# A graph layer on one core: a second column tile per block, and segment sums added up in PSUM

## The chip, the cores and the metric

The kernel runs on one core of one Trainium2 chip. The metric is the device time of an execution in microseconds (us); below is better. The engines' names here: TensorE is PE, VectorE DVE, ScalarE ACT, GpSimd POOL, SyncE SP.

## The reference, cut to what matters

```python
# x: 12500 x 128, edges: 212500 x 128, all float32; dst is sorted
msg = relu(concat([x[src], edge_attr]) @ W_msg + b_msg)      # one row per edge
summed = segment_sum(msg, dst, 12500); counts = segment_sum(1, dst, 12500)
mean_msg = summed / max(counts, 1)
h = concat([x, mean_msg]) @ W_upd + b_upd
h = relu(layernorm(h) * gamma + beta + x)
out = layernorm(x + h)                                        # one row per node
```

## The kernel before, in words

**Tiling.** The edges are cut into 104 blocks of 2048, a block into 4 groups (quarters) of 4 tiles of 128 edges. The nodes are cut into tiles of 120; block b also updates node tile b - 2 (`LAG`). The product `y = x @ W_msg[:128] + b` is made once for all nodes and stored in DRAM (`y_rows`); after that each edge only needs its row of y.

**A group, in the order of the engines.** POOL gathers y rows for a tile with one indirect DMA (L520) into one of 8 ring slots `rows`. PE multiplies the edges' features with the lower half of `W_msg` into a PSUM bank (`edge_products`, L622). DVE adds the gathered rows to it and writes `msg` (L1035). ACT applies the relu (L447). DVE compares the targets with a range to get a one-hot of 48 columns per tile (`make_onehot`, L859). PE multiplies messages and one-hot for the sums (L630), and a matrix of ones and the one-hot for the counts (L634), into one of two PSUM banks. DVE adds that bank to a window of a ring of four node segments in SBUF (`accumulate`, L872); where the window lies is read from a list into registers (`bases_of`, four values a block).

**The column tile.** The last tile of each block (`COLUMN_TILE`, of 16) isn't gathered by POOL. A transposed copy of x lies in SBUF, a node a column. DVE and ACT copy the 128 columns that the next block's last tile needs, one 4-byte column per instruction (DVE L1000, ACT L436), 64 each, 16 in each quarter of a block. Each copy takes its source address from a register; a list of addresses arrives by DMA (`column_list`), and `register_values` (L299) loads 16 of them at once with one instruction of the engine's sequencer. PE then makes that tile's product with the upper half of `W_msg` (L624), for which it needs all columns before the fourth quarter. So POOL has 15 gathers a block.

**The update of a node tile** is spread over a block's quarters on DVE: `first` (roll the overlap of one segment into the next, L923) in quarter 1, `second` (mean, product with `W_upd`, first statistics, L941 to L914) in quarter 2, `third` (normalise, gamma, beta, relu, second statistics; it also clears a segment, L968) and `fourth` (second normalisation, L980) in quarter 3. ACT gives the two square roots (`square_root`, L424), in quarters 2 and 3, ahead of that quarter's column copies. PE makes the update's three products (L653 to L655) in quarter 2.

**What sets the order.** Every engine has one program order, written out by hand, and semaphores join them. DVE's quarter s is: one-hot; (quarter 1: `first`); wait for PE's product and for the gather; message addition; register load and 16 copies; accumulation of the group before; `second` or `third` and `fourth`. ACT's quarter is: wait for the message, relu, (square root), register load, 16 copies. Blocks 6 to 101 run in a loop of four blocks (`Fori`, L487 on ACT, L1086 on DVE). SP issues the transfers: `fetch` brings a block's edges, a node tile and the next list, and stores finished rows.

Of the kernel before, what the change touches and what calls it, by code (L numbers as in the profile page):

```python
# [29 lines left out]
P = 128  # L30
# [15 lines left out]
COLUMN_TILE = TILES - 1  # L46
DVE_COLUMNS = 64
ACT_COLUMNS = P - DVE_COLUMNS
# [26 lines left out]
def graph_layer(nc, xT, x_rows, edgesT, src_tiles, dst_tiles, dst_rows, w_msg, b_msg, w_upd, b_upd, gamma, beta,  # L75
# [8 lines left out]
    SEG = NT + WINDOW  # L84
    assert (NB - 2 - LISTED) % QUAD == 0 and LISTED % 2 == 0
# [6 lines left out]
    columns_dram = nc.dram_tensor("columns_of_blocks", [NB, P], I32).ap()  # L92

    with ExitStack() as ctx:
# [11 lines left out]
        onehot = sb("onehot", [P, GROUPS, GROUP, WINDOW])  # L106
# [55 lines left out]

        ring = carve(2 * SEGMENTS * SEG).rearrange("p (a n) -> p a n", a=2)
        turned_x = carve(2 * P).rearrange("p (a n) -> p a n", a=2)
        turned_at = [2 * SEGMENTS * SEG + half * P for half in range(2)]
        column_f = carve(NB)
        column_i = carve(P).bitcast(I32)
        column_at = carve(2 * P).bitcast(I32).rearrange("p (a n) -> p a n", a=2)
        places = carve(1 + GROUPS * NB).bitcast(I32)
        y_out = acc[:, 1, COLS - STAGED:COLS].rearrange("p (k n) -> p k n", k=YRING)  # L170
# [21 lines left out]
        hp = banks[:, 6:8, :]  # L192

# [18 lines left out]
        acc_zeroed = sem("acc_zeroed")  # L212
# [20 lines left out]
        acc_done = sem("acc_done")  # L233
# [32 lines left out]
        STEPS = 13  # L266
# [20 lines left out]
        def segment(t):  # L287

            return slice(t % SEGMENTS * SEG, t % SEGMENTS * SEG + SEG)

        def products_of(half):
            return [(hp[0:NT, half, 0:F], hp[0:NT, half, F:2 * F], hp[0:NT, half, 2 * F:2 * F + 1])]

        def products_of_last():
            return [(hp[0:NT, 0, t * F:(t + 1) * F], hp[0:NT, 1, t * F:(t + 1) * F],
                     hp[0:NT, 0, REST * F + t:REST * F + t + 1]) for t in range(REST)]
# [18 lines left out]
        def _(sp):  # L315
# [27 lines left out]
            def fetch(i, half, stores=True, lists=True):  # L343
# [11 lines left out]
                if lists:  # L355

                    sp.wait_ge(dve_columns, GROUPS * (b - LISTED) + 1)
                    sp.wait_ge(act_columns, GROUPS * (b - LISTED) + 1)
                    column_list(b + 1, 1 - half)
# [6 lines left out]
            fetch(2, 1, lists=False)  # L366
            sp.wait_ge(columns_out, 16)
            column_list(LISTED, 0)
            with sp.Fori(0, QUADS) as k:
                for q in range(QUAD):  # L370
                    fetch(LISTED // 2 + 2 * k + q // 2, q % 2)
            fetch(NB // 2 - 1, 0, lists=False)
# [34 lines left out]
        def _(act):  # L407
# [5 lines left out]
            def zero(columns):  # L413
                act.activation(columns, zeros[:, :].to_broadcast([P, columns.shape[1]]), ACT.Copy).then_inc(acc_zeroed, 1)

# [11 lines left out]
            def columns(i, half, s):  # L427

                slot = 1 - half
                each = ACT_COLUMNS // GROUPS  # L430
                at = DVE_COLUMNS + s * each
                values = register_values(mybir.EngineType.Activation, column_at[0:1, slot, at:at + each],
                                         COLUMN_BASE, COLUMN_BASE + 4 * (n_nodes - 1))
                for e, value in enumerate(values):
                    to = turned_at[slot] + at + e + COLS
# [4 lines left out]
            def relu(i, half, updates=True, ahead=False):  # L440
                b = block_of(i, half)
                if ahead:
# [11 lines left out]
            zero(ring[:, :, :].rearrange("p a n -> p (a n)"))  # L454
# [27 lines left out]
            relu(1, 0)  # L482
            relu(1, 1)
            relu(2, 0)
            act.nop().then_inc(act_columns, 1)
            relu(2, 1, ahead=True)
            with act.Fori(0, QUADS) as k:  # L487
                for q in range(QUAD):
                    relu(LISTED // 2 + 2 * k + q // 2, q % 2, ahead=True)
            relu(NB // 2 - 1, 0)  # L490
            relu(NB // 2 - 1, 1)
# [18 lines left out]
        def _(pool):  # L510
# [77 lines left out]
        def _(pe):  # L588
# [24 lines left out]
            def edge_products(s, edges, early=None, turned=None):  # L613


                for j in range(GROUP):
                    tile = GROUP * s + j
                    x_cols = early_turned[early][:, j * P:(j + 1) * P] if early is not None else None
                    if turned is not None and tile == COLUMN_TILE:
                        x_cols = turned  # L620
# [17 lines left out]
            def sum_group(group, s, first=False):  # L638

                bank = s % 2  # L640
                pe.wait_ge(relu_done, group + 1)
                pe.wait_ge(onehot_ready, group + 1)
# [15 lines left out]
            def update_tile(n, half, seg, landed_at):  # L658
# [536 lines left out]
```

## Time and profile before

| | us |
|---|---|
| median of 3 runs | 2001.32 (2001.31 to 2002.0) |
| the profiled execution | 2006.81 |
| its span in the trace | 2005.0 |

| engine | busy us | share of the span |
|---|---|---|
| PE, matmul | 1594.3 | 80% |
| PE, weight load | 1549.3 | 77% |
| DVE | 1396.6 | 70% |
| ACT | 946.0 | 47% |
| POOL | 1501.9 | 75% |

Busy time counts the work of an engine itself. The time in which its sequencer loads registers, waits or branches is idle time of the engine in these figures; in a profile's row the sequencer's own instructions carry a q behind the engine's name (ACTq). "Idle before" a group names what released the engine; "issue" is said where it waited for nothing that the trace shows.

### The profile page before, as it was taken

What the parts mean: (1) busy time and instruction counts of PE and PEld (TensorE: products, weight loads), DVE (VectorE), ACT (ScalarE), POOL (GpSimd) and SP (SyncE); (2) the same over time, 40 slices, a digit from 0 to 9 for tenths busy, and PEclk for the clock granted to TensorE, in tenths of its full rate; (3) what the DMA queues carried; (4) which work ended last, traced back from release to release, by engine and by line L of the source; (5) the groups of instructions that cost most, each with busy time, mean ns of one, the idle gap of its engine ahead of it and who ended that gap; (6) DMA issues with size and microseconds to landing.
All of it is one profiled execution on the core that took longest, in us unless ns stands there. A gap on an engine that the chain in (4) does not pass through costs nothing.

```text
span 2005.0 us, 45381 instructions
## 1 busy us (share of the span) xinstructions
PE 1594.3 (80%) x9490; PEld 1549.3 (77%) x9490; DVE 1396.6 (70%) x9280; ACT 946.0 (47%) x6845; POOL 1501.9 (75%) x1575
## 2 busy tenths in 40 slices
PE   6989767777879777878878779878777887788776
PEld 5879767777878777878878779777777877788776
DVE  4467777767767667767767767667667667767674
ACT  1235555445455454454445444545545544545541
POOL 7777777777777777777777777777777777777773
PEclk8965677766555666555556655556666556556565
DMA  9744344434434334344344344343343343343341
GB/s 295 237 140 124 107 127 126 124 106 127 125 106 127 120 109 126 108 123 126 105 126 124 105 128 122 106 127 123 106 128 122 107 127 109 122 127 115 114 123 42
DMA packets 127598, 250.11 MB, mean 125 GB/s; under 512 B 46056, under 2 KB 85282, under 8 KB 113890
## 3 DMA queue, kind: packets, MB, share of 16 engines
q1 hardware_dynamic: 75337, 141.59, 21.3%
q0 software_dynamic: 50048, 102.60, 19.0%
q10 hardware_dynamic: 1921, 3.43, 0.6%
q14 instruction: 280, 2.29, 0.4%
q8 instruction: 12, 0.20, 0.0%
HBM read 234.43 MB, written 13.06 MB: 123 GB/s over the span
## 4 chain that ended last, share of the span: by engine, by line
POOL 72%; issue 23%; PE 2%; DVE 1%; DMA 1%; ACT 0%; POOLq 0%; SPq 0%; DVEq 0%
POOL rows L520 72%; PE banks L598 1%; DMA acc<-xT 1%; DVE acc L772 0%; DMA y_rows<-acc 0%; PE banks L624 0%; PE banks L622 0%; DMA rows<-y_rows,src_idx 0%; PE banks L609 0%; DVE most L788 0%; DVE least L786 0%; PE banks L653 0%; PE banks L630 0%; ACT rows L419 0%; DVE stats L909 0%
## 5 line engine op out<-in xcount | busy, mean ns | idle before, releaser
L520 POOL DMA_INDIRECT rows<-y_rows,src_idx x1468 | 1406.6, 958 | 447.7 <-issue 447.7
L630 PEld LDWEIGHTS banks<-onehot,msg 128*128 128x128 f32 x3328 | 667.4, 297 | 416.4 <-issue 273.7
L630 PE MATMUL banks<-onehot,msg 128*128 128x48 f32 x3328 | 684.0, 372 | 374.4 <-ACT msg L447 367.6
L622 PE MATMUL banks<-wm,edge_buf 128*128 128x128 f32 x3328 | 756.0, 397 | 0.0
L436 ACT ACTIVATE acc<-acc 128x4 uint8 x6208 | 633.4, 190 | 218.6 <-issue 215.6
L622 PEld LDWEIGHTS banks<-wm,edge_buf 128*128 128x128 f32 x3328 | 659.9, 293 | 0.0
L1000 DVE COPY acc<-acc 128x4 uint8 x6208 | 505.3, 197 | 183.6 <-issue 183.4
L447 ACT ACTIVATE msg<-msg 128x512 f32<-128x512 f32 x416 | 258.9, 622 | 278.0 <-DVE msg L1035 243.4
L1035 DVE TENSOR_TENSOR msg<-banks,rows 128x512 f32<-128x512 f32 x404 | 277.3, 686 | 149.8 <-DMA rows<-y_rows,src_idx 126.6
L424 ACT ACTIVATE stdev<-moments,eps 120x1 f32<-120x1 f32 (+1 forms) x206 | 60.7, 294 | 511.3 <-DVE moments L914 508.1
L859 DVE TENSOR_TENSOR onehot<-iota_f,dst_rel 128x192 f32<-128x192 f32 x416 | 146.4, 352 | 109.9 <-issue 106.1
L634 PEld LDWEIGHTS banks<-onehot,ones 128*128 128x128 bf16 x1664 | 161.1, 150 | 0.0
L634 PE MATMUL banks<-onehot,ones 128*128 128x48 bf16 x1664 | 138.3, 211 | 0.0
L872 DVE TENSOR_TENSOR acc<-acc,banks 128x96 f32 x416 | 103.5, 249 | 19.2 <-PE banks L634 16.2
L653 PE MATMUL banks<-wu,xT_buf 128*120 128x128 f32 x204 | 77.4, 483 | 0.0
L654 PE MATMUL banks<-wu,acc 128*120 128x128 f32 x210 | 66.3, 420 | 0.0
L909 DVE BATCH_NORM_STATS2 stats<-hid 120x6 f32<-120x128 f32 x204 | 60.0, 294 | 7.1
L520 POOL DMA_INDIRECT rows<-y_rows,first_idx x48 | 47.6, 992 | 14.9 <-issue 14.9
L920 DVE RECIPROCAL rstd<-stdev 120x1 f32<-120x1 f32 (+1 forms) x206 | 32.6, 158 | 37.3 <-ACT stdev L424 36.9
L624 PE MATMUL banks<-wm,acc 128*128 128x128 f32 x194 | 56.6, 391 | 0.0
L654 PEld LDWEIGHTS banks<-wu,acc 128*120 128x120 f32 x210 | 56.1, 322 | 0.0
L655 PEld LDWEIGHTS banks<-ident,acc 128*120 128x120 f32 x210 | 56.1, 322 | 0.0
(90 smaller groups left out, 721.4 us busy)
## 6 DMA issues: line engine op xcount, KB each, us to landing
edge_buf<-edgesT SPq DMA_DIRECT2D x104, 1024.0 KB
rows<-y_rows,src_idx POOLq DMA_INDIRECT x1468
acc<-xT SPq DMA_DIRECT2D x25, 256.0 KB, 6.5
y_rows<-acc SPq DMA_DIRECT2D x25, 256.0 KB, 5.2
xT_buf<-xT SPq DMA_DIRECT2D x102, 60.0 KB
x_buf<-x_rows SPq DMA_DIRECT2D x102, 60.0 KB
out<-out_buf SPq DMA_DIRECT2D x102, 60.0 KB
acc<-columns_of_blocks SPq DMA_DIRECT2D x97, 0.5 KB
```

Source lines behind the costliest of these rows:

```text
L436: ins = act.activation(x_bytes[:, 4 * to:4 * to + 4], x_bytes[:, bass.ds(value - COLUMN_BASE, 4)], ACT.Copy)
L447: act.activation(msg[:, s, :], msg[:, s, :], ACT.Relu).then_inc(relu_done, 1)
L520: pool.indirect_dma_start(into[:, j * F:(j + 1) * F], None, table, bass.IndirectOffsetOnAxis(ap=indices[:, tile:tile + 1].bitcast(U32), ax ...
L622: last = pe.matmul(z, edges[:, tile * P:(tile + 1) * P], wm[:, 1, :], start=True, stop=x_cols is None)
L630: pe.matmul(bank_sum, msg[:, s, j * F:(j + 1) * F], hot[:, j, :], start=(first and j == 0), stop=(final and j == GROUP - 1), skip_group_ch ...
L634: last = pe.matmul(bank_count, ones[:, :], hot[:, j, :].bitcast(BF16)[:, 1::2], start=(first and j == 0), stop=(final and j == GROUP - 1), ...
L653: pe.matmul(own, x_t(t), wu[:, 0, :], start=True, stop=True, skip_group_check=True)
L654: pe.matmul(summed, total(t), wu[:, 1, :], start=True, stop=True, skip_group_check=True)
L859: dve.tensor_tensor(onehot[:, s, :, :], iota_f[:, 0:WINDOW].unsqueeze(1).to_broadcast([P, GROUP, WINDOW]), dst_rel[:, b, s, :].unsqueeze(2 ...
L872: dve.tensor_tensor(ring[:, :, bass.ds(base, WINDOW)], ring[:, :, bass.ds(base, WINDOW)], sums[:, s % 2, 0:2 * WINDOW].rearrange("p (a w) ...
L1000: ins = dve.tensor_copy(x_bytes[:, 4 * to:4 * to + 4], x_bytes[:, bass.ds(value - COLUMN_BASE, 4)])
L1035: dve.tensor_tensor(msg[:, s, :], zp[:, s, :], rows[:, slot, :], ALU.add).then_inc(added[slot], 1)
```

## The change

A second tile of each block is taken from columns: `COLUMN_TILES` is 2, the last two tiles, so 256 columns a block, 112 on DVE and 144 on ACT, and 14 gathers on POOL. Each quarter's share is copied in two chunks, 16 and 12 on DVE, 20 and 16 on ACT, each with a register load of its own. A chunk's load is issued behind the copies of the chunk before, and the first of a quarter behind the last of the quarter before; the list's place in SBUF changes.

The four segments move from SBUF into four PSUM banks. PE adds each group's sums into its place there, with an address from a register (four values loaded per block by PE), and the counts with 32 columns of ones; `accumulate` is gone. A segment is copied to SBUF by ACT (`copy_segment`, 128 x 336) behind the relu of quarter 1, and DVE's `first`, now in quarter 2 ahead of the message addition, adds the overlap of the last one. DVE makes one one-hot a block for all 16 tiles (768 columns a partition) instead of four, and `fourth` moves to quarter 0 of the next block, behind its copies. ACT's roots stand ahead of its copies, as before. SP brings the first list ahead of `fetch(2, 1)`.

```diff
-COLUMN_TILE = TILES - 1
-DVE_COLUMNS = 64
+COLUMN_TILES = 2
+COLUMNS = COLUMN_TILES * P
+DVE_CHUNKS = (16, 12)
+ACT_CHUNKS = (20, 16)
+DVE_COLUMNS = GROUPS * sum(DVE_CHUNKS)
@@ ACT
-            def columns(i, half, s):
-                values = register_values(mybir.EngineType.Activation, column_at[0:1, slot, at:at + each], ...)
+            def copy_segment(i, half, bank, before):
+                b = block_of(i, half)
+                act.wait_ge(sums_ready, GROUPS * b)
+                if before:
+                    act.wait_ge(upd_step, STEPS * (b - 3) + 1)
+                act.activation(seg_sums[:, half, :, :].rearrange("p a n -> p (a n)"), banks[:, bank, 0:2 * SEG], ACT.Copy)\
+                   .then_inc(seg_copied, 1)
                 if ahead:
-                    act.wait_ge(columns_in[1 - half], 16 * (i + half - LISTED // 2 + 1))
+                    values = load_columns(slot, at, ACT_CHUNKS[0])
                 for s in range(GROUPS):
+                    if s == GROUPS - 1 and listed:
+                        act.wait_ge(columns_in[half], 16 * (i + 2 - LISTED // 2))
                     act.wait_ge(added[GROUPS * half + s], i + 1)
                     act.activation(msg[:, s, :], msg[:, s, :], ACT.Relu).then_inc(relu_done, 1)
+                    if s == 1 and updates:
+                        copy_segment(i, half, bank, before)
                     if s >= 2 and updates:
                         square_root(b - LAG, s - 2)
                     if ahead:
-                        columns(i, half, s)
+                        for k, many in enumerate(ACT_CHUNKS):
+                            copy_columns(slot, at, values)
+                            at += many
+                            if k + 1 < len(ACT_CHUNKS) or s + 1 < GROUPS:
+                                values = load_columns(slot, at, ACT_CHUNKS[(k + 1) % len(ACT_CHUNKS)])
@@ POOL
-                        tiles = min(tiles, GROUP - 1)
+                        tiles = min(tiles, GROUP - COLUMN_TILES)
@@ PE
-                if not first:
-                    pe.wait_ge(acc_done, group - 1)
-                window_sums(sums[:, bank, 0:WINDOW], sums[:, bank, WINDOW:2 * WINDOW], s, onehot[:, s, :, :])\
-                    .then_inc(sums_ready, 1)
+                for j in range(GROUP):
+                    pe.matmul(seg_places[:, bass.ds(place, WINDOW)], msg[:, s, j * F:(j + 1) * F],
+                              onehot[:, half, GROUP * s + j, :], start=False, stop=(j == GROUP - 1), skip_group_check=True)
+                for j in range(GROUP):
+                    last = pe.matmul(seg_places[0:COUNTED, bass.ds(place + SEG, WINDOW)], ones[:, 0:COUNTED],
+                                     onehot[:, half, GROUP * s + j, :].bitcast(BF16)[:, 1::2],
+                                     start=False, stop=(j == GROUP - 1), skip_group_check=True)
+                last.then_inc(sums_ready, 1)
@@ DVE, run_block
-                bases = bases_of(GROUPS * b - 1, GROUPS)
+                make_onehot(i, half)
+                if ahead:
+                    values = load_columns(slot_next, at, DVE_CHUNKS[0])
                 for s in range(GROUPS):
-                    make_onehot(i, half, s)
-                    if s == 1 and updates:
-                        dve.wait_ge(acc_done, GROUPS * b)
+                    if s == 2 and updates:
                         first()
...
                     if ahead:
-                        columns(i, half, s)
-                    accumulate(group - 1, (s - 1) % GROUPS, bases[s])
+                        for k, many in enumerate(DVE_CHUNKS):
+                            copy_columns(slot_next, at, values)
+                            at += many
+                            if k + 1 < len(DVE_CHUNKS) or s + 1 < GROUPS:
+                                values = load_columns(slot_next, at, DVE_CHUNKS[(k + 1) % len(DVE_CHUNKS)])
+                    if s == 0 and updates and before:
+                            fourth(out_stored[1 - half], 16 * (i + half - 2))
                     if s == 2 and updates:
                         second(node_in[half], 32 * i)
                     if s == 3 and updates:
                         third()
-                            fourth(out_stored[half], 16 * (i - 1))
```

## Rows read from the trace of the kernel before

**Rows 1.** The page, part 4: shares of the chain that ended last.
```profile
POOL 72%; issue 23%; PE 2%; DVE 1%; DMA 1%; ACT 0%; POOLq 0%; SPq 0%; DVEq 0%
```

**Rows 2.** Groups, 203-1935 us: line, shapes, count | busy us, mean ns | idle before, releaser.
```profile
L520 POOL DMA_INDIRECT rows<-y_rows,src_idx x1372 | 1313.8, 958 | 418.4 <-issue 418.4
...
L1000 DVE COPY acc<-acc 128x4 uint8 x5885 | 479.3, 197 | 174.7 <-issue 174.6
```

**Rows 3.** DVE in order of time: start us, us, what, [idle before <-releaser].
```profile
1006.12 0.35 DVE L980 TENSOR_SCALAR out_buf<-hid,moments,rstd 120x128 f32<-120x128 f32 x1
...
1047.72 0.41 DVE L859 TENSOR_TENSOR onehot<-iota_f,dst_rel 128x192 f32<-128x192 f32 x1 [3.71 <-issue]
...
1064.26 0.35 DVE L980 TENSOR_SCALAR out_buf<-hid,moments,rstd 120x128 f32<-120x128 f32 x1
1064.93 0.36 DVE L859 TENSOR_TENSOR onehot<-iota_f,dst_rel 128x192 f32<-128x192 f32 x1 [0.32 <-issue]
...
1066.52 1.25 DVE L1000 COPY acc<-acc 128x4 uint8 x16 [0.60 <-issue]
1067.68 0.24 DVE L872 TENSOR_TENSOR acc<-acc,banks 128x96 f32 x1
1067.85 0.34 DVE L859 TENSOR_TENSOR onehot<-iota_f,dst_rel 128x192 f32<-128x192 f32 x1
...
1071.63 0.69 DVE L1035 TENSOR_TENSOR msg<-banks,rows 128x512 f32<-128x512 f32 x1 [0.61 <-DMA rows<-y_rows,src_idx]
1072.80 1.40 DVE L1000 COPY acc<-acc 128x4 uint8 x16 [0.48 <-issue]
...
1074.28 0.28 DVE L941 TENSOR_TENSOR xbeta<-x_buf,beta_b 120x128 f32<-120x128 f32 x1
...
1075.84 0.18 DVE L914 BATCH_NORM_AGGREGATE moments<-stats 120x2 f32<-120x6 f32 x1
...
1078.87 0.16 DVE L920 RECIPROCAL rstd<-stdev 120x1 f32<-120x1 f32 x1
...
1080.78 0.18 DVE L914 BATCH_NORM_AGGREGATE moments<-stats 120x2 f32<-120x6 f32 x1
1081.32 0.17 DVE L920 RECIPROCAL rstd<-stdev 120x1 f32<-120x1 f32 x1 [0.36 <-ACT stdev L424]
1081.52 0.38 DVE L980 TENSOR_SCALAR out_buf<-hid,moments,rstd 120x128 f32<-120x128 f32 x1
```

**Rows 4.** ACT in order of time, 1005.5 to 1009 us.
```profile
1005.59 0.29 ACT L424 ACTIVATE stdev<-moments,eps 120x1 f32<-120x1 f32 x1 [1.87 <-DVE moments L914]
1006.67 1.64 ACT L436 ACTIVATE acc<-acc 128x4 uint8 x16 [0.78 <-issue]
1008.21 0.61 ACT L447 ACTIVATE msg<-msg 128x512 f32<-128x512 f32 x1
```

**Rows 5.** Sequencers' instructions of a line: duration ns min/median/max, first and last start us.
```profile
L299 DVEq TENSOR_LOAD <-acc x493: 313/1099/1301, 61.7 to 1986.9; - x165
L299 ACTq TENSOR_LOAD <-acc x388: 1004/1020/1224, 133.3 to 1952.7; - x194
...
L299 DVEq TENSOR_LOAD <-acc x1: 356/356/356, 1006.3 to 1006.3; - x1
...
L496 ACTq TENSOR_LOAD <-violation x1: 283/283/283, 1999.5 to 1999.5; - x1
...
L446 ACTq ALU_OP  x1: 35/35/35, 1007.2 to 1007.2; - x1
...
L487 ACTq COMPARE_BRANCH  x1: 45/45/45, 1045.0 to 1045.0; - x1
L487 ACTq FUSED_REGOPS  x1: 59/59/59, 1048.6 to 1048.6; - x1
```

**Rows 6.** Waits, 203 to 1935 us: us in total, times, longest.
```profile
ACT stdev L424 <- DVE moments L914: 451.6, 182, 3.3
```

**Rows 7.** Busy time by stretch: PE, PEld, DVE, ACT, POOL, PE's clock, DMA, GB/s.
```profile
203.00:1935.00 1732.00, 1380.10 (x8095) 1341.65 (x8096) 1237.00 (x8551) 865.11 (x6424) 1313.61 (x1372) 0.60 0.39 119
```

More of the change, by code:

```diff
@@ L285, in block_of, with products_of, seg_bank @@
             return 2 * i + half
[L287 to L296, printed above, removed]
+        def products_of(bank):
+            return [(banks[0:NT, bank, 0:F], banks[0:NT, bank, F:2 * F], banks[0:NT, bank, 2 * F:2 * F + 1])]
+        def seg_bank(t):
+            return 4 + t % SEGMENTS
         def register_values(eng, ap, least, most):
@@ L371, in _ @@
                     fetch(LISTED // 2 + 2 * k + q // 2, q % 2)
-            fetch(NB // 2 - 1, 0, lists=False)
+            fetch(NB // 2 - 1, 0)
             fetch(NB // 2 - 1, 1, lists=False)
@@ L715, in _ @@
             pe.wait_ge(column_f_made, 1)
-            pe.matmul(hp[0:NB, 0, 0:P], column_f, ident[:, :], start=True, stop=True,
-                      skip_group_check=True).then_inc(columns_turned, 1)
-            run_block(2, 0, seg=segment(2))
-            run_block(2, 1, seg=segment(3))
+            for c in range(COLUMN_TILES):
+                last = pe.matmul(banks[0:NB, c, 0:P], column_f[:, c, :], ident[:, :], start=True, stop=True,
+                                 skip_group_check=True)
@@ L966, in third @@
                     did(dve.scalar_tensor_tensor(r, r, 0.0, x_t, ALU.max, ALU.add))
[L967 to L970 removed]
+                    if zeroed is not None:
+                        zero_segments(zeroed, zeroed + 1)
                     moments_of(1)
@@ L985, in update_steps, with update_tile @@
                 return first, second, third, fourth
-            def update_tile(n, slot, segs, stats_sems, stats_at, at_node=None):
-                return update_steps(n, 1, slot, x_buf[:, slot, :, :], xbeta, hid, out_buf[:, slot, :, :],
-                                    segs, stats_sems, stats_at, at_node)
-            def columns(i, half, s):
-                slot = 1 - half
-                each = DVE_COLUMNS // GROUPS
-                at = s * each
-                values = register_values(mybir.EngineType.DVE, column_at[0:1, slot, at:at + each],
-                                         COLUMN_BASE, COLUMN_BASE + 4 * (n_nodes - 1))
+            def update_tile(n, slot, bank, roll, stats_sems, stats_at, zeroed=None, done_before=0):
+                return update_steps(n, 1, bank, x_buf[:, slot, :, :], xbeta, hid, out_buf[:, slot, :, :],
+                                    roll, stats_sems, stats_at, zeroed, done_before)
@@ L1005, in run_block, with roll @@
                 b = block_of(i, half)
+                slot_next = 1 - half
                 if updates:
-                    first, second, third, fourth = update_tile(b - LAG, half, [segment(seg), segment(seg + 1)],
-                                                               stats_ready[2 * half:2 * half + 2], i)
-                bases = bases_of(GROUPS * b - 1, GROUPS)
+                    def roll():
+                        dve.wait_ge(seg_copied, b - LAG + 1)
+                        if not before:
+                            return dve.nop()
+                        return add_overflow(seg_sums[:, half, :, :], seg_sums[:, 1 - half, :, :])
+                    first, second, third, _ = update_tile(b - LAG, half, bank, roll, stats_ready[2 * half:2 * half + 2], i,
+                                                          zeroed=bank - 4)
@@ L1010, in run_block @@
+                if updates and before:
+                    _, _, _, fourth = update_tile(b - LAG - 1, 1 - half, bank, None,
+                                                  stats_ready[2 * (1 - half):2 * (1 - half) + 2], i + half - 1,
+                                                  done_before=STEPS - 2)
+                at = 0
+                make_onehot(i, half)
+                if ahead:
+                    values = load_columns(slot_next, at, DVE_CHUNKS[0])
                 for s in range(GROUPS):
@@ L1141, in _ @@
                     t = m - 1
-                    first, second, third, fourth = update_tile(t + UPDATES, 0, [], g_stats, m, t * NT)
+                    first, second, third, fourth = update_tile(
+                        t + UPDATES, 0, 6, lambda: dve.tensor_copy(sums_now[:, :, :], acc[:, :, bass.ds(t * NT, NT)]),
+                        g_stats, m)
                     first()
```

293 lines of the change are left out of this document (149 added, 144 removed).

## The prediction

> **What bounds the kernel now.** I read the shares of the page first, then the chain that ended last, the costliest groups, the waits of the steady part, and last one block on VectorE (DVE) and ScalarE (ACT) in order of time.
>
> The chain is GpSimd (POOL) for 72% of the span and "issue" for 23% [rows 1]. The reader is to see that these are one thing: 1372 indirect gathers of the steady part take 1313.8 us, and before each the engine spends its own issue time, 418.4 us in all, with no other releaser [rows 2]. That is 1732.2 / 1372 = 1.263 us a gather. A block has 15 gathers, 18.94 us; four blocks on DVE, from one out_buf instruction to the fourth after it, take 1081.52 - 1006.12 = 75.40, or 18.85 us a block [rows 3]. POOL sets the pace and waits for nobody.
>
> The second thing to see is how close DVE stands behind it. The block from 1064.26 to 1081.52 took 17.26 us with one wait for a gather (0.61), so DVE's own need is 16.65 us. Once in four blocks the loop's branch adds idle time before the one-hot: 3.71 us where 0.32 is usual [rows 3]; 3.39 / 4 = 0.85. DVE needs 17.5 of 18.85 us. ACT has room: it waits 451.6 us for moments alone in the 92 blocks [rows 6], 4.9 us a block.
>
> The third is what a register load costs. The sequencer's load of 16 values takes 1.10 us on DVE and 1.02 on ACT; of 4 values 0.356; of one value 0.283 [rows 5]. Between 4 and 16 that is 0.062 us a value, so I estimate 0.85 for 12 values and 1.27 for 20 on ACT. The engine goes on with what is queued while its sequencer loads. How far ahead it gets is seen on ACT: the 16 copies start at 1006.67, 0.096 us apart (next instruction at 1008.21), yet the sequencer is at the next quarter's register operation (L446) at 1007.2, when about 6 have started [rows 4, 5]. So some 10 copies, 0.95 us, can hide a load that stands behind them.
>
> **The change part by part.**
>
> *Gathers.* One of 15 goes, in 97 blocks: POOL's need falls from 18.94 to 14 x 1.263 = 17.68 us. This is the whole gain on offer, some 1.2 us a block, and it arrives only if nothing else needs more.
>
> *DVE copies.* 112 a block instead of 64. Sixteen take 1067.68 - 1066.52 = 1.16 us [rows 3], 0.0725 each: 48 x 0.0725 = +3.48 us.
>
> *DVE loads.* Today four loads stand behind a message addition and show as 174.6 / 92 = 1.90 us idle ahead of the copies [rows 2], and the load of bases as 0.32 [rows 3]; 2.22 together. After: two loads a quarter. The one of 12 values runs while the 0.69 us addition and 16 copies drain: 0.1 us idle. The one of 16 values for the next quarter is issued behind 12 copies. It is queued in front of the next addition, the roll, `second` and `fourth`, and the sequencer is only some 0.5 us ahead of the engine there; 1.10 + 0.15 for the semaphores that follow - 0.5 = 0.75 us idle, three times a block (the last quarter issues none). At the block's start one load lies under the wide one-hot: 0.3. Sum 0.4 + 2.25 + 0.3 = 2.95, so +0.7. Bounds: idle 0 if the loads are hidden wholly; 7 x 1.17 (the addition-to-copy distance 1071.63 to 1072.80, nothing hidden [rows 3]) = 8.2. I take 2.95, the value that the lookahead seen on ACT gives.
>
> *DVE, what goes.* Four accumulations, 0.17 each in pitch (1067.68 to 1067.85): -0.68. Four one-hots of 0.36 less 0.09 overlap become one over 768 columns. 192 columns take 0.36 and 512 of an addition 0.69 [rows 3], about 0.001 a column, so 0.36 + 0.59 = 0.95, 0.86 with overlap: -0.2. The 0.36 us wait for the second square root (1081.32) is gone since `fourth` comes a quarter later: -0.36. The memset of a segment keeps its size but goes to PSUM, which no memset here shows: 0, and at most 0.24 either way, what the nearest instruction that touches PSUM takes in all (L872, 1067.68).
> DVE's need: 16.65 + 3.48 + 0.7 - 0.68 - 0.2 - 0.36 = 19.6, with the loop's branch 20.4 us.
>
> *ACT.* 144 copies x 0.096 = 13.8; four relus of 0.61 less 0.09 of overlap, 2.1; two square roots 0.4; the new segment copy between the 0.29 of the root and the 0.61 of 512 columns [rows 4], nearer the latter by size, 0.45 less overlap, 0.37. Idle behind loads: 1.02 + 0.05 against 0.95 + 0.096, next to nothing, 0.05; 20 values and a semaphore, 1.27 + 0.1 against the same, 0.35. Four of each: 1.6. Sum 18.3. Its branch holds the sequencer from 1045.0 to 1048.6 [rows 5]; 3.5 less 0.95 of queue, over four, 0.65. ACT's need: 18.95 us. Bound below 16.7 + 0.65, if no load shows; above, all eight loads bare, 16.7 + 9.2 + 0.65 = 26.5.
> Of how many instructions wait in ACT's queue the rows show 10 unstarted ones. The Trainium skill (Advanced Engine Details and Errata, "Engine Queue Depths") gives ScalarE and VectorE a queue of 8. By 8, each load would be hidden for 0.19 us less, ACT would need 20.4 and the kernel some 22 us a block, near 2300 us, the third rival's case.
>
> *The hand-overs.* ACT copies the segment, DVE rolls it, adds the message, copies 28 columns with two loads, does `second` (1074.28 to 1076.02, 1.74 us [rows 3]) and ACT takes the root *ahead* of its copies. From the end of the segment copy: 0.15 + 3.45 + 1.74 = 5.35 to the moments; root 0.35; then DVE's next quarter and `third` (2.8 + 2.1 and 0.15 of waits, 5.05, 1078.87 to 1080.96 being `third`) give the second moments at 10.4; root 0.35; 36 copies with loads 3.85; relu 0.53, copies 3.85; relu 0.53, segment copy 0.45: 19.95 us. So the ring DVE-ACT turns in 20.0 us, just above DVE's 19.6; with the branches (both engines' stalls lie beside each other) +0.8: **20.8 us a block**.
>
> *PE, sums into PSUM.* The wait for DVE's accumulation goes, a product of two passes and a register load of 4 values (0.36) come. PE is busy 1380 us of 1732 at clock 0.60 [rows 7], 15.0 us a block; at 1.2 GHz (0.5) throughout 18.0, plus 0.6: under 20.8, so 0. The list's transfer moved ahead of `fetch(2, 1)` and SP's waits for columns have a block of time: 0.
> "Aligned loads": the lists of before already start at multiples of four values, and a load's 0.356 for four against 1.10 for 16 is what four such pieces cost. I count no gain.
>
> **Sum.** 97 blocks have copies (6208 / 64). (20.8 - 18.85) x 97 = +189. In the last two blocks gathers are no longer late: -5. The profiled execution took 2006.8 us (span 2005.0); 2006.8 + 189 - 5 = 2190.8. It lies 5.5 above the median 2001.3, so 2185 for the median.
>
> **Rivals.**
> *Loads hidden (faster).* One mechanism: the load idle on DVE. If the sequencer is further ahead, or loads from the new list addresses are short, the 2.95 us go and DVE needs 16.65 + 0.85 = 17.5, ACT 17.4, POOL's 17.68 rules again: 97 x (18.85 - 17.9) = -92, about 1910 us. It decides from the point where the idle falls below 1.0 us a block. For it: copies run from a queue 10 deep. Against: on DVE a load of 16 shows 0.48 us idle even behind a 0.69 us addition (1072.80).
> *PE carries the block.* The loads half hidden, PE at 0.5 clock with 18.6 us: about 1970 to 2050 us, either sign. For it: PE is the busiest engine by the page. Against: it idles 20% and waits for relus.
> *More than I count.* The ring DVE-ACT with loads nearly bare, 22 to 24 us a block: 2300 to 2500 us. For it: the bare price of a load, and a loop body on ACT twice as long. Against: the lookahead in [rows 4, 5].
>
> **How the numbers follow.** Forecast (slower, 2100 to 2270) 0.58; loads hidden 0.20; PE or a tie 0.10 (half of it faster, 0.02 same); more than I count 0.12. Time 2185. The range 1915 to 2270 leaves out about 0.08 below and 0.10 above; the likeliest case's own is 2100 to 2270. A measurement of this kernel can tell 0.2%, 4 us. Faster 0.25, same 0.03, slower 0.72.
>
> **What would show it.** POOL's gathers with idle time released by DVE's additions instead of "issue" alone; DVE's copies at 0.0725 and ACT's at 0.096 a piece; a load of 12 near 0.85 and of 20 near 1.27; 0.75 us of DVE idle behind the second group of copies in three quarters; blocks of 20 to 21 us. A period near 17.7 us with POOL never idle would prove me wrong, and so would loads far under these durations.

## The result, and the profile after

The changed kernel takes 2216.43 us in the median of 4 runs (2214.93 to 2217.68), the kernel before 2001.66 us (2001.31 to 2005.11) beside it: a ratio of 1.107, 95% interval 1.105 to 1.109. It is slower by 215 us; 2185 were forecast, in a range of 1915 to 2270. The profiled execution took 2215.5 us (span 2213.6), that of before 2006.8.

The page, part 4, of the kernel after: shares of the chain that ended last.

```profile
PE 48%; DVE 21%; ACT 20%; issue 7%; ACTq 2%; DMA 1%; DVEq 1%; POOL 0%; SPq 0%; POOLq 0%
```

POOL, 72% of the chain before [rows 1], is gone from it. What stands there instead is three engines that release one another: a ring. The page, part 5, of after shows the groups that the forecast priced.

```profile
L541 POOL DMA_INDIRECT rows<-y_rows,src_idx x1371 | 1298.4, 947 | 733.9 <-issue 390.2
L436 ACT ACTIVATE acc<-acc 128x4 uint8 x13968 | 1390.4, 190 | 5.6 <-issue 5.5
...
L1004 DVE COPY acc<-acc 128x4 uint8 x10864 | 883.5, 199 | 23.1 <-issue 3.3
...
L898 DVE TENSOR_TENSOR acc<-iota_f,dst_rel 128x768 f32<-128x768 f32 x104 | 99.8, 959 | 73.3 <-issue 70.9
```

Over the whole execution the 1468 gathers of before are now 1371, 97 fewer. The mean one takes about as long as before (947 ns against 958 in [rows 2]). POOL is idle for 733.9 us, of which 390.2 are its own issue; the rest it waits for others. The waits of after from 203 to 2140 us (us in total, times, longest) say for whom.

```profile
PE banks L668 <- ACT msg L460: 349.3, 186, 5.6
POOL rows L541 <- DVE msg L1055: 340.6, 92, 6.6
ACT stdev L426 <- DVE moments L935: 180.0, 185, 1.8
ACT msg L460 <- issue: 143.5, 370, 3.2
DVE acc L1008 <- ACT acc L446: 71.1, 92, 1.0
DVE acc L898 <- issue: 70.9, 23, 3.4
DVE xbeta L949 <- issue: 63.7, 93, 1.0
DVE msg L1055 <- PE banks L645: 58.1, 90, 0.9
DVE rstd L941 <- issue: 55.1, 92, 0.7
```

POOL waits for DVE's message addition, once a block, 3.7 us. DVE waits for ACT's segment copy (L1008 is the roll), ACT for DVE's moments, PE for ACT's relu, and DVE for a product of PE, 90 times. The last is the one the forecast did not have. The rows of DVE in order of time (start us, us, what, [idle before <-releaser]) give the pace and the place of each:

```profile
994.62 0.35 DVE L986 TENSOR_SCALAR out_buf<-hid,moments,rstd 120x128 f32<-120x128 f32 x1
...
1051.42 0.69 DVE L1055 TENSOR_TENSOR msg<-banks,rows 128x512 f32<-128x512 f32 x1 [0.43 <-issue]
1052.03 2.27 DVE L1004 COPY acc<-acc 128x4 uint8 x28
1054.91 0.16 DVE L941 RECIPROCAL rstd<-stdev 120x1 f32<-120x1 f32 x1 [0.61 <-issue]
...
1059.36 0.26 DVE L1008 TENSOR_TENSOR acc<-acc 128x96 f32<-128x96 f32 x1 [0.97 <-ACT acc L446]
...
1062.94 0.29 DVE L949 TENSOR_TENSOR xbeta<-x_buf,beta_b 120x128 f32<-120x128 f32 x1 [0.56 <-issue]
...
1064.58 0.18 DVE L935 BATCH_NORM_AGGREGATE moments<-stats 120x2 f32<-120x6 f32 x1
1065.59 0.69 DVE L1055 TENSOR_TENSOR msg<-banks,rows 128x512 f32<-128x512 f32 x1 [0.83 <-PE banks L645]
...
1070.13 0.18 DVE L935 BATCH_NORM_AGGREGATE moments<-stats 120x2 f32<-120x6 f32 x1
1073.54 0.96 DVE L898 TENSOR_TENSOR acc<-iota_f,dst_rel 128x768 f32<-128x768 f32 x1 [3.22 <-issue]
...
1078.82 0.35 DVE L986 TENSOR_SCALAR out_buf<-hid,moments,rstd 120x128 f32<-120x128 f32 x1
```

Four blocks from out_buf to out_buf take 1078.82 - 994.62 = 84.20 us, where before they took 75.40 [rows 3]. Over the 91 blocks between the out_buf instructions at 217.44 and 2125.24 us the mean is 20.96 us, against 18.85: 97 x 2.11 = 205 of the 209 us between the two profiled executions. ACT in the same stretch, the partner of DVE in the ring:

```profile
1058.36 0.63 ACT L460 ACTIVATE msg<-msg 128x512 f32<-128x512 f32 x1 [0.19 <-issue]
1058.89 0.43 ACT L446 ACTIVATE acc<-banks 128x336 f32<-128x336 f32 x1
...
1064.79 0.29 ACT L426 ACTIVATE stdev<-moments,eps 120x1 f32<-120x1 f32 x1 [1.18 <-DVE moments L935]
...
1070.35 0.29 ACT L426 ACTIVATE stdev<-moments,eps 120x1 f32<-120x1 f32 x1 [0.63 <-DVE moments L935]
1070.55 3.58 ACT L436 ACTIVATE acc<-acc 128x4 uint8 x36
1077.14 0.63 ACT L460 ACTIVATE msg<-msg 128x512 f32<-128x512 f32 x1 [3.01 <-issue]
...
1082.00 0.43 ACT L446 ACTIVATE acc<-banks 128x336 f32<-128x336 f32 x1
```

From one segment copy to the next, 1082.00 - 1058.89 = 23.11 us, with the loop's branch in it; in the three other blocks of a turn it is 20.3. Next comes the part of the ring that the forecast missed, PE's; it is called PE's limb from here on. Quarters and messages are counted from 0, so message 3 is the block's last; the relu of quarter 1 is the second of the block. PE in order of time:

```profile
1059.12 1.94 PE L668 MATMUL banks<-acc,msg 128*128 128x48 f32 x8
1060.99 0.34 PE L672 MATMUL banks<-acc,ones 128*32 128x48 bf16 x4
1061.26 0.78 PE L681 MATMUL banks<-wu,xT_buf 128*120 128x128 f32 x2
...
1062.54 1.63 PE L643 MATMUL banks<-wm,edge_buf 128*128 128x128 f32 x6
1063.96 0.63 PE L645 MATMUL banks<-wm,acc 128*128 128x128 f32 x2
1064.39 0.63 PE L643 MATMUL banks<-wm,edge_buf 128*128 128x128 f32 x2
1064.81 0.64 PE L645 MATMUL banks<-wm,acc 128*128 128x128 f32 x2
```

The second relu of the block ends at 1058.99. PE then does, without a gap, the sum of group 1 (L668, L672), the update's products (L681 to L683) and quarter 3's edge products with both column tiles (L645, the turned columns of x), until 1065.45; message 3 follows at 1065.59. DVE had finished its moments at 1064.76. From the start of the segment copy (1058.89) to message 3 are 6.70 us, and 6.70 is the median of the blocks too.

The register loads of L304 in after (duration ns min/median/max):

```profile
L304 DVEq TENSOR_LOAD <-acc x776: 842/1048/1372, 131.7 to 2156.7; - x194
L304 ACTq TENSOR_LOAD <-acc x776: 1005/1196/1483, 131.8 to 2161.5; - x194
L304 PEldq TENSOR_LOAD <-acc x105: 313/332/1084, 59.6 to 2190.4; - x105
```

Two sizes lie in each of the first two rows: single loads take 0.84 to 0.86 us for 12 values and 1.10 for 16 on DVE, 1.02 for 16 and 1.25 for 20 on ACT.

### The profile page after: what moved, and what is told of

It is laid out like the page before. It is cut to its first block, busy times and chain, and to the rows that moved or that the text cites. A ratio compares the mean times of both kernels' runs of the same rounds, so it can differ in the third digit from the quotient of the medians.

```text
span 2213.6 us, 57644 instructions
## 1 busy us (share of the span) xinstructions
PE 1796.4 (81%) x9686; PEld 1656.6 (75%) x9687; DVE 1661.5 (75%) x13212; ACT 1720.6 (78%) x14707; POOL 1393.6 (63%) x1478
## 3 DMA queue, kind: packets, MB, share of 16 engines
q1 hardware_dynamic: 75339, 141.70, 18.6%
## 4 chain that ended last, share of the span: by engine, by line
PE 48%; DVE 21%; ACT 20%; issue 7%; ACTq 2%; DMA 1%; DVEq 1%; POOL 0%; SPq 0%; POOLq 0%
PE banks L643 17%; PE banks L668 17%; ACT acc L436 15%; DVE acc L1004 10%; PE banks L645 4%; DVE msg L1055 3%; PE banks L681 3%; ACT msg L460 3%; PE banks L672 2%; ACTq L304 2%; PE banks L682 2%; DVE hid L970 2%; DVE banks L905 2%; ACT stdev L426 1%; DVE hid L965 1%
## 5 line engine op out<-in xcount | busy, mean ns | idle before, releaser
L541 POOL DMA_INDIRECT rows<-y_rows,src_idx x1371 | 1298.4, 947 | 733.9 <-issue 390.2
L436 ACT ACTIVATE acc<-acc 128x4 uint8 x13968 | 1390.4, 190 | 5.6 <-issue 5.5
L668 PE MATMUL banks<-acc,msg 128*128 128x48 f32 x3328 | 714.8, 383 | 378.4 <-ACT msg L460 370.1
L668 PEld LDWEIGHTS banks<-acc,msg 128*128 128x128 f32 x3328 | 675.3, 301 | 455.4 <-issue 455.3
L1004 DVE COPY acc<-acc 128x4 uint8 x10864 | 883.5, 199 | 23.1 <-issue 3.3
L643 PEld LDWEIGHTS banks<-wm,edge_buf 128*128 128x128 f32 x3328 | 677.1, 295 | 19.5 <-issue 1.3
L1055 DVE TENSOR_TENSOR msg<-banks,rows 128x512 f32<-128x512 f32 x404 | 278.3, 689 | 124.5 <-PE banks L645 60.6
L898 DVE TENSOR_TENSOR acc<-iota_f,dst_rel 128x768 f32<-128x768 f32 x104 | 99.8, 959 | 73.3 <-issue 70.9
L672 PE MATMUL banks<-acc,ones 128*32 128x48 bf16 x1664 | 136.3, 210 | 0.0
L645 PE MATMUL banks<-wm,acc 128*128 128x128 f32 x388 | 118.1, 406 | 0.0
L672 PEld LDWEIGHTS banks<-acc,ones 128*32 128x32 bf16 x1664 | 82.0, 108 | 33.8
L645 PEld LDWEIGHTS banks<-wm,acc 128*128 128x128 f32 x388 | 102.9, 324 | 0.0
L1008 DVE TENSOR_TENSOR acc<-acc 128x96 f32<-128x96 f32 x104 | 27.1, 260 | 79.2 <-ACT acc L446 78.3
L681 PE MATMUL banks<-wu,xT_buf 128*120 128x128 f32 x204 | 79.5, 493 | 0.0
```

The lines of the kernel that those rows point to most:

```text
L541: pool.indirect_dma_start(into[:, j * F:(j + 1) * F], None, table, bass.IndirectOffsetOnAxis(ap=indices[:, tile:tile + 1].bitcast(U32), ax ...
L643: last = pe.matmul(z, edges[:, tile * P:(tile + 1) * P], wm[:, 1, :], start=True, stop=x_cols is None)
L645: last = pe.matmul(z, x_cols, wm[:, 0, :], start=False, stop=True)
L668: pe.matmul(seg_places[:, bass.ds(place, WINDOW)], msg[:, s, j * F:(j + 1) * F], onehot[:, half, GROUP * s + j, :], start=False, stop=(j = ...
L672: last = pe.matmul(seg_places[0:COUNTED, bass.ds(place + SEG, WINDOW)], ones[:, 0:COUNTED], onehot[:, half, GROUP * s + j, :].bitcast(BF16 ...
L681: pe.matmul(own, x_t(t), wu[:, 0, :], start=True, stop=True, skip_group_check=True)
```

## The experiments

Theory A throughout: the columns cost DVE and ACT so much that these two, chained by segment copy, moments and roots, set the block. B, with a wording of its own in each run: something else does (PE, or an engine by itself). In runs 5 to 8, A2 is theory A with PE's limb in the ring, and A3 says that DVE's own program alone sets the block. Each ratio is against the kernel before as run beside it on the same chip. The medians of before in these series lie between 1996.4 and 1999.9 us, against 2001.7 beside after, so the differences from after given below in us can be off by some 5 us.

**1. What was on offer.** The kernel before, without its 15th gather (that tile's rows stay what they were in the ring slot, and DVE's wait counts one gather less):

```diff
-    tiles = min(tiles, GROUP - 1)
+    tiles = min(tiles, GROUP - 2)
```

> The kernel before, with the 15th gather of blocks 6 to 102 left out (that tile adds old rows), nothing copied in its place: the gain on offer from 14 gathers. Theory A (in the changed kernel the ring of DVE and ACT, made of column copies and register loads, sets the block): here DVE needs 17.5 and POOL 17.7 us a block, so about 17.9 and 1905 us. Theory B (PE sets the block of the changed kernel): PE needs some 18.6 us already here, so about 1980 us.

1919.98 us, ratio 0.961 (0.957 to 0.965). The page's chain is no longer POOL's:

```profile
PE 51%; DVE 21%; ACT 12%; issue 8%; ACTq 4%; DVEq 3%; DMA 1%; SPq 0%; POOLq 0%
```

A gather less, paid for with nothing, is worth 4%. A block takes 17.98 us, so even then other engines are in the way before POOL's 17.68 is reached: the time lies 15 us above theory A's and 60 below B's.

**2. After without columns.** All 256 copies and their loads are left out, and the turned tiles read other columns:

```diff
-    for e, value in enumerate(values):
-        ins = dve.tensor_copy(x_bytes[...], x_bytes[:, bass.ds(value - COLUMN_BASE, 4)])
-    ins.then_inc(dve_columns, 1)
+    dve.nop().then_inc(dve_columns, 1)        # the same on ACT
```

> The changed kernel without any of its 256 column copies and their register loads (the two tiles are multiplied from the first columns of x instead). Same work for PE and POOL. A: POOL's 14 gathers rule, 17.7 us a block, about 1885 to 1900 us. B: PE has all its work, so still 20 us a block or more, over 2120 us.

1902.15 us in a single run (before 1996.37). POOL is back with 74% of the chain and "issue" with 23%. Everything else that the change brings (sums into PSUM, PE's second turned tile, the segment copy) fits under POOL's gathers: 17.8 us a block. PE by itself as the cause of the slowdown is refuted: with the same products it would carry the block here too.

**3. One column tile.** After with the columns of before:

```diff
-COLUMN_TILES = 2
+COLUMN_TILES = 1
-DVE_CHUNKS = (16, 12)
-ACT_CHUNKS = (20, 16)
+DVE_CHUNKS = (16,)
+ACT_CHUNKS = (16,)
```

> The changed kernel with one column tile: 16 copies a quarter on each engine, one register load each, issued behind the copies; sums in PSUM, wide one-hot, segment copy and late fourth as changed. A: ring and DVE fall below POOL's 18.85 us, about 2000 us, no change against before. B: PE loses one product of a block only (0.6 us): about 2150 us.

2009.82 us, ratio 1.005 (1.002 to 1.008). So all of the 10.7% but half a per cent comes with the second tile. The other parts of the change bring nothing where POOL sets the pace. Of the half per cent, POOL's gathers being 1.266 us apart instead of 1.263 make 1468 x 0.003 = 4 us; the rest was not located.

**4. Copies without loads.** The 256 copies stay and read fixed addresses, so the loads are left out:

```diff
-    return register_values(mybir.EngineType.DVE, column_at[0:1, slot, at:at + many], ...)
+    return range(many)                        # the same on ACT
```

> The changed kernel with all 256 copies, but from fixed addresses: the sixteen register loads a block are left out (wrong columns are copied). A: the ring loses three times 0.4 us on ACT and some 0.95 us on DVE, 2.1 us of 21.0, so 18.9 us a block, about 2010 us (DVE alone 16.7 + 0.9). B: unchanged, about 2200 us.

2090.11 us in a single run, where theory A said 2010 and B 2200. The loads are worth 126 us, 1.3 us a block, and not the 2.1 that A gave them; some 90 of the 215 us stay without them. In this trace message 3 still starts 6.70 us after the segment copy, waiting for PE in 86 blocks, although DVE's moments come at 5.4 instead of 6.0. This miss showed the limb: DVE's part of the ring was shortened, and PE's took over.

**5. PE's limb, shortened.** After without the products that count the edges of a segment (the counts are then zero):

```diff
-    for j in range(GROUP):
-        last = pe.matmul(seg_places[0:COUNTED, bass.ds(place + SEG, WINDOW)], ones[:, 0:COUNTED], ...)
```

> The changed kernel without the four products of ones and one-hot per group (the counts of the segments are left out, 0.3 to 0.4 us of PE a group at the clock granted). After the first runs theory A2 says: the ring of hand-overs DVE-ACT sets the block, and PE's part from a relu to the next product is a side branch of it about as long as DVE's: 0.3 to 0.6 us a block less, 30 to 60 us, 2155 to 2185. B (PE's own work sets the block, as its 48% of the chain would say): 4 x 0.35 = 1.4 us a block, 135 us or more, under 2080.

2173.31 us, ratio 1.087 (1.080 to 1.094): 43 us less than after, 0.45 us a block. Message 3 starts 6.25 us after the segment copy and waits for PE's turned products 46 times in 82 blocks, where it was 90 in 92. The limb is real and small: beyond 0.45 us DVE's own path (moments, load, addition) is next. TensorE's granted clock is the same as in after (0.596 and 0.597 in the mean), so it is not the clock that gave this.

**6. Four columns a quarter moved from DVE to ACT.** DVE copies 24, ACT 40:

```diff
-DVE_CHUNKS = (16, 12)
-ACT_CHUNKS = (20, 16)
+DVE_CHUNKS = (12, 12)
+ACT_CHUNKS = (20, 20)
```

> The changed kernel with four columns a quarter moved from DVE to ACT (DVE 12 and 12, ACT 20 and 20; same 256 copies, same count of loads). A2: three ACT quarters of the ring grow by 4 x 0.096 + 0.25 = 0.63 each, two DVE quarters shrink by 0.29 + 0.25: 21.0 + 1.9 - 1.0 = 21.9 us a block, about 2300 us. A3 (DVE's own program alone sets it): DVE loses 16 x 0.0725 and 0.25 three times, 1.9 us: about 2035 us. B: unchanged.

2308.15 us, ratio 1.155 (1.151 to 1.158). Sixteen copies were moved from DVE to ACT in a block, and if DVE alone set the pace the kernel would be near 2035. It lost 92 us. DVE waits for the segment copy 254 us in 78 blocks instead of 71 in 92, up to 3.4 at a time. ACT's time is in the ring, copy for copy.

**7. The short load last.** The same counts, with the chunks' sizes exchanged, so that the load that DVE issues at a quarter's end is the one of 12 values:

```diff
-DVE_CHUNKS = (16, 12)
-ACT_CHUNKS = (20, 16)
+DVE_CHUNKS = (12, 16)
+ACT_CHUNKS = (16, 20)
```

> The changed kernel with the two chunks of a quarter exchanged (DVE 12 then 16, ACT 16 then 20): the shorter load now stands at a quarter's end, behind more copies. Same copies and values. If the idle time behind a load is what the copies queued ahead of it leave uncovered, DVE's end-of-quarter idle falls from 0.75 to 0.35 and nothing else grows much: in the ring -0.4 us a block and more if DVE's own program counts, 40 to 100 us: 2115 to 2175. If the total of values counts, unchanged, 2216.

2246.53 us, ratio 1.124 (1.120 to 1.127): slower by 30 us where a gain of 40 to 100 was expected, a plain miss. Waits of this kernel, 203 to 1900 us:

```profile
DVE acc L1004 <- issue: 100.3, 317, 0.5
...
ACT acc L436 <- issue: 61.7, 319, 0.3
...
DVE xbeta L949 <- issue: 15.2, 40, 0.6
```

The end load did shrink as meant (xbeta's idle, 63.7 to 15.2 us). But in quarter 2 that idle lay beside PE's limb and was worth nothing, while the load of 16 in the middle now stands behind 12 copies only and shows 0.32 us in every quarter, a place that showed nothing in after (23.1 us over 10864 copies). Quarter 3 only lost by this, since no load stands at its end: message 3 starts at 6.70 us as before, but DVE's second moments come 11.29 us after the segment copy's end instead of 11.01 (medians of the blocks without branch), and that is most of the 0.33 us by which such a block is longer. DVE's idle time for its own sequencer is nearly the same in sum (1.78 us a block without the branch, 1.66 in after); the place of each piece in the ring is what decides.

**8. The segment copy earlier.** It stands in quarter 0 ahead of the copies instead of in quarter 1:

```diff
-    if s == 1 and updates:
+    if s == 0 and updates:
         copy_segment(i, half, bank, before)
```

> The changed kernel with ACT's segment copy moved from behind the relu of quarter 1 to behind that of quarter 0, ahead of that quarter's copies. A2: the ring is opened (DVE's roll no longer waits for ACT's copies of quarter 0 and its second relu), DVE's 0.77 us of waiting a block and part of PE's limb go: 0.5 to 0.9 us a block, 2130 to 2170. A3 or B: unchanged, or slower where ACT waits for PE's sum of the block before.

2241.75 us, ratio 1.121 (1.117 to 1.127), again a miss, and again by PE's limb: message 3 hangs on the second relu, not on the segment copy, and waits for PE's products 81.9 us in 79 blocks. So the ring is not opened; the 0.43 us instruction only moved into the part between the first and the second relu, 4.65 us where it was 4.30, and 0.35 x 97 = 34 us is more than the 25 that it cost.

**9. The roots behind the copies.** The segment copy is left where it is. This undoes no part of the change: the kernel before has its roots ahead of the copies as well, and the expectation's "again, as before the change" is mistaken. There POOL set the pace and ACT's wait for the moments (4.9 us a block) held nothing up:

```diff
-    if s >= 2 and updates:
-        square_root(b - LAG, s - 2)
     if ahead:
         ...
+    if s >= 2 and updates:
+        square_root(b - LAG, s - 2)
```

> The changed kernel with ScalarE's two square roots behind the quarter's column copies again, as before the change (the segment copy stays ahead of them). Theory A (a ring of DVE and ACT sets the block): in the trace after, ACT's square root stands and waits for DVE's moments for 180 us in the 92 blocks, 1.96 us a block, with its 36 copies queued behind the waiting root. With the copies first that wait goes, the root is at hand about 8.5 us after the segment copy where DVE's third needs it at about 9.4, and ACT needs 19.0 us a block, DVE 19.5, so about 19.7 us a block instead of 20.98: 2090 us (2070 to 2120). Theory B (the order of root and copies does not matter, each engine's own work or PE does): 2216 us, within 15. Theory C (the late root now holds third and fourth back, which is what its place ahead of the copies avoids): above 2230.

2153.2 us, ratio 1.077 (1.074 to 1.080): 63 us less than after. Direction as theory A says, B and C refuted, size missed (2090). The waits of this kernel, 203 to 1900 us, 83 blocks:

```profile
DVE acc L898 <- issue: 64.2, 21, 3.3
DVE xbeta L949 <- issue: 53.1, 84, 1.0
DVE rstd L941 <- issue: 50.5, 83, 0.7
DVE acc L1008 <- issue: 48.6, 83, 0.8
DVE msg L1055 <- issue: 43.6, 113, 0.5
```

DVE hardly waits for another engine any more (3.9 us for PE in all, nothing for ACT), only for its own sequencer, and the page's chain is DVE 58%, PE 19%, "issue" 16%. A block takes 20.36 us, and this is DVE's own need: the ring is open. So of the 2.1 us a block that the change costs, DVE's own need makes 1.5 and the hand-overs of the ring only 0.6. The expectation on record had put that need at 19.5; the forecast's own sum was 19.6 and 0.85 for the branch, 20.4, and the second term had been dropped.

**10. PE's order.** Quarter 3's edge products stand ahead of the sum of group 1 and the update:

```diff
+    if s < GROUPS - 1 or not hoisted:
+        products(s)
+    if s == GROUPS - 2 and hoisted:
+        products(GROUPS - 1)          # then the sum of group s - 1 and the update, as before
```

> The changed kernel with PE's order altered: quarter 3's edge products (the two turned tiles in them) stand ahead of the sum of group 1 and of the update, instead of behind them. In the trace after, message 3 on DVE always waits for these products and starts 6.70 us after the segment copy, while DVE itself is through with second at 6.02 and its next load at about 6.25. Theory A (the missed limb of the ring is PE's path from the second relu through sum, update and products to message 3): message 3 comes 0.45 us earlier, 20.5 us a block, 2174 us (2155 to 2190), the same gain as without the counts' products. Theory B (message 3 is late for another reason, DVE's load or turned columns that come late): unchanged, 2216 within 8, or slower if the products now wait for columns.

2188.4 us, ratio 1.095 (1.092 to 1.098): 28 us less than after, inside the range of theory A and outside B's. PE in this kernel, in order of time:

```profile
1006.23 3.27 PE L643 MATMUL banks<-wm,edge_buf 128*128 128x128 f32 x14
1009.34 0.39 PE L645 MATMUL banks<-wm,acc 128*128 128x128 f32 x2
...
1011.13 0.48 PE L681 MATMUL banks<-wu,xT_buf 128*120 128x128 f32 x2
```

The products of two quarters follow one another (x14) and the update (L681) comes behind them. Message 3 starts 6.0 to 6.3 us after the segment copy in three of four blocks, but still at 6.66 in the first, where DVE's own moments are late (6.43); hence 28 / 97 = 0.29 us a block and not 0.45. TensorE's granted clock is higher in this run (0.659 in the mean against 0.597), so how much of the 28 us is the order's and how much the clock's isn't separated.

**11. All orders at once.** Roots behind the copies, products ahead, and eight blocks in a turn of the loop (`QUAD = 8`):

> Both orders at once (roots behind the copies, quarter 3's products ahead of the sum of group 1) and eight blocks in a turn of the loop instead of four, which halves how often the branch is paid. Theory A: the ring is open, DVE's own work rules: 19.5 less 0.4 for the branch, about 19.0 us a block, 2040 us (2010 to 2075). Theory B (a ring with PE, or ACT's own 19 us with loads, still rules): 2090 to 2130. A loop twice as long could also cost more than its branch, then above roots.

2117.03 us, ratio 1.059 (1.057 to 1.062): outside theory A's range and inside B's. The trace doesn't show B's cause, though: the page's chain is DVE 62%, from 203 to 1900 us DVE has no wait for ACT and waits for PE 0.25 us a block. A block takes 19.94 us, 0.4 less than in run 9, and DVE's idle time at the loop's branch comes 0.36 us a block lower (35.3 us in all where it was 64.2). So the gain is mostly the branch, paid half as often; what PE's order brings by itself in this run was not measured apart. Theory A's mechanism stands and its number was off: the expectation (2040) had the same missing 0.85 as run 9's; with 20.4 - 0.4 = 20.0 the same sum gives 2216 - 97 x 0.96 = 2123.

**12. Half of the change.** As run 11, with two column tiles in the even blocks and one in the odd:

```diff
-    tiles = min(tiles, GROUP - COLUMN_TILES)
+    tiles = min(tiles, GROUP - COLUMN_TILES + b % 2)
...
+    chunks = DVE_CHUNKS if slot_next == 0 else (16,)      # the same on ACT
```

> As the run before (roots behind the copies, quarter 3's products ahead, eight blocks a turn), and two column tiles only in every other block, one in the rest: 14.5 gathers a block, 96 column copies... in the mean 12 more on DVE and 20 more on ACT than with one tile. POOL needs 14.5 x 1.263 = 18.3 us a block, DVE in the mean of its 19.0 and about 16.9 about 18.0, ACT less than both. Theory A (no ring left, two engines near each other): 18.4 us a block, 1955 us (1935 to 1980), faster than before by 2%. Theory B (the blocks with two tiles set their own 19.0 and the blocks with one tile POOL's 18.9 + branch, nothing is averaged since buffers are only two deep): 1985 to 2010, no gain over before.

1966.3 us in the median of 4 runs (1959.82 to 1969.66), ratio 0.983 (0.980 to 0.985): faster than both kernels, by 1.7% against before, inside theory A's range (1935 to 1980). The page, part 5, and the waits of this kernel, 203 to 1900 us:

```profile
L544 POOL DMA_INDIRECT rows<-y_rows,src_idx x1419 | 1354.2, 954 | 437.1 <-issue 430.2
```

```profile
POOL rows L544 <- DVE msg L1068: 6.9, 7, 2.1
```

POOL waits for DVE 6.9 us in all and sets the pace again with (1354.2 + 437.1) / 1419 = 1.262 us a gather; 14.5 gathers are 18.3 us, and the blocks take 18.4 in the mean. A long block and a short one are averaged, so theory B (1985 to 2010) fell. The roots, PE's order and the longer loop are part of this kernel; whether it would be faster than before without them wasn't run. The chain of this page is DVE 46%, PE 29%: the others are hardly any slower than POOL, and which of them would stop a further step wasn't tried.

## Why the prediction was right, and where its steps were not

*POOL off the path, by DVE's late additions.* As forecast: 340.6 us of waits for L1055. Of the 1.2 us a block on offer, run 2 shows 1.07 (17.77 us a block against 18.84) and run 1 shows 0.86.

*Loads.* 0.85, 1.10, 1.02, 1.27 us were priced; 0.84 to 0.86, 1.10, 1.02 and 1.25 are measured. The rival "loads hidden" fell.

*Idle behind the loads on DVE.* 2.95 us a block forecast. With nothing beside it (run 9) the waits for issue other than the branch's are (53.1 + 50.5 + 48.6 + 43.6) / 84 = 2.3 us: 0.58 to 0.63 at a quarter's end where 0.75 was said, and next to nothing in the middle. DVE's need in that run, 20.36 us, is the forecast's 20.4. As its idle part came out 0.6 lower, its work is as much higher, so the two errors cancel by luck, and no single row shows where the work lies.

*ACT.* Its loads show 0.18 to 0.24 us ahead of a relu, where 0.40 a quarter was counted. A load of 20 values takes 1.25 us and leaves 0.18 idle, so 1.07 us, 11 copies of 0.096, ran from the queue meanwhile: the lookahead of [rows 4, 5]. The Trainium skill (Advanced Engine Details and Errata, "Engine Queue Depths") gives ScalarE and VectorE of this chip a queue of 8. By that figure the idle would be, as an estimate, 1.25 - 0.77 = 0.48. The measured 0.18 decides, and the rival near 2300 us did not come.

*The ring.* Right in its mechanism for DVE and ACT: it was opened by run 9 (roots) and lengthened by runs 6 and 8. By its own stations: moments forecast at 5.35 after the segment copy's end, measured 1064.76 - 1059.32 = 5.44. Second moments 10.4 after its end forecast, measured 1070.31 - 1059.32 = 10.99. Second moments to the next segment copy: forecast 0.35 + 3.85 + 0.53 + 3.85 + 0.53 = 9.1, measured 8.8 in the median of the blocks without branch. From start to start 20.3 measured, 20.0 forecast. That the two are so close is partly luck: DVE's and PE's side came out 0.6 longer, ACT's side 0.3 shorter.

*PE costed at nothing: the step that failed.* The prediction compared PE's busy time of a block with the block ("under 20.8, so 0"). The busy time itself was well forecast (18.0 + 0.6 = 18.6 us a block; from 1000 to 1084 us it is 74.50 / 4 = 18.6). PE isn't full, but the stretch from the second relu to message 3 is: 6.46 us of products in one row, of which the forecast saw none. It put message 3 late by 0.6 us by its own stations; taking it away was worth 0.45 (run 5) and 0.29 (run 10). It is why the loads alone were worth less (run 4) and why two repairs of the ring missed (runs 7 and 8).

*The branch.* 0.8 a block forecast: the block with it has 23.1 instead of 20.3, 2.8 / 4 = 0.7. DVE's own idle at that place is 3.0 to 3.4 us. The Trainium skill (Advanced Engine Details and Errata, "Control Flow Timing") has a compare-and-branch at about 108 ns; by that the loop's end would hardly show. [Rows 5] has the instruction itself at 0.045 us on ACT, but the sequencer's next one starts 3.6 us after it. What fills that time no run here shows; run 11 got half of it back.

*Wide one-hot and memset.* 0.95 forecast, 0.959 measured; the memset in PSUM takes 0.34, as in SBUF. The remark on aligned loads doesn't follow from its figures (four loads of 0.356 are 1.42 us, not 1.10), but it stood for no gain and entered no sum.

*The sum.* +189 for the blocks forecast, +205 measured (20.96 against 20.8 a block): 16 us. The 5 us at the end did not come back, and 4 more lie outside the 97 blocks. The last 6 are no part of the kernel: the forecast took its median 5.5 us below the profiled execution, as in before, and the median of after lies 0.9 above it. That makes the 31 us between 2185 and 2216. The 2 in 10 for "loads hidden" was too much for what [rows 3] showed against it.

## What to carry to other kernels

Before work is taken from the bounding engine, write down what the engines behind it need, own loads and branches included: here DVE had 1.3 us of room and got 2.9 to carry, and half of the second tile (run 12, with both orders altered and the longer loop) fitted where the whole did not. When orders are chained across engines, follow each message back through every engine, also the one with idle time, since a busy share says nothing of a stretch without gaps. An instruction put ahead of a queue "to be early" makes the whole queue wait for its input: ACT's root cost 63 us so in the changed kernel, and nothing that shows in the kernel before, where POOL set the pace.

## What was not expected of the hardware

TensorE's granted clock in after is 0.50, the lower level of 1.2 GHz, in this stretch, while it is busy for 89% of it (busy PE, PEld, DVE, ACT, POOL, then PE's clock, DMA share, GB/s):

```profile
1000.00:1084.00 84.00, 74.50 (x361) 68.48 (x360) 64.64 (x537) 69.58 (x606) 52.89 (x57) 0.50 0.33 104
```

Two turned products take 0.63 us there and 0.39 at 1009.34 us of run 10, shown above. The stretch around them has a mean of 0.73, since the granted clock goes from the lower level to the upper one (2.4 GHz) within it, at 1009.3 us:

```profile
1006.00:1012.00 6.00, 5.94 (x43) 5.68 (x42) 4.62 (x49) 5.81 (x54) 4.48 (x6) 0.73 0.43 100
```

So the length of PE's limb depends on the clock too, and by how much the 0.50 in after is a consequence of the order of its work isn't settled by these runs.
